# A masked maximum that scales, negates and keeps a minimum in one VectorE instruction

## The diff under test

Before, the VectorE instruction computes scores + mask, stores that and keeps the row maximum; a second one multiplies the maximum by minus the query factor; and the exponential computes exp(r_q * prob + neg_top). After, the first instruction multiplies by the column `neg_r_q` where it multiplied by 1.0, stores the negated scaled scores and keeps their minimum, which is `neg_top`; the exponential computes exp(-prob + neg_top). The buffers `r_q` and `top` and the semaphore `biased` go away, and so does the instruction that made `r_q` once a step, with the wait ahead of it.

```diff
             def softmax_exp(i, h):
-                act.wait_ge(biased, i.times(4, h + 1))
+                act.wait_ge(maxed, i.times(4, h + 1))
                 act.activation(prob[:, i.parity, h, :], prob[:, i.parity, h, :], ACT.Exp, bias=neg_top[:, h:h + 1],
-                               scale=r_q[i.parity][:, h:h + 1], accum_out=den[:, h:h + 1]).then_inc(expd, 1)
+                               scale=-1.0, accum_out=den[:, h:h + 1]).then_inc(expd, 1)
...
                 dve.wait_ge(s_done, i.times(4, h + 1))
+                if not i.first:
+                    dve.wait_ge(expd, i.times(4, h - 3))
                 held(dve, dve_held)
                 dve.tensor_tensor_reduce(prob[:, p, h, :].rearrange("p (a k) -> p a k", a=2),
                                          ps[:, BANK_S + 2 * (h % 2):BANK_S + 2 * (h % 2) + 2, 0:KEYS // 2],
-                                         mask[p][:, :].rearrange("p (a k) -> p a k", a=2), 1.0, -3.0e38, ALU.add, ALU.max,
-                                         top[:, h:h + 1]).then_inc(maxed, 1)
-                dve.wait_ge(maxed, i.times(4, h + 1))
-                if not i.first:
-                    dve.wait_ge(expd, i.times(4, h - 3))
-                dve.tensor_tensor(neg_top[:, h:h + 1], top[:, h:h + 1], neg_r_q[p][:, h:h + 1], ALU.mult).then_inc(biased, 1)
+                                         mask[p][:, :].rearrange("p (a k) -> p a k", a=2), neg_r_q[p][:, h:h + 1], 3.0e38,
+                                         ALU.add, ALU.min, neg_top[:, h:h + 1]).then_inc(maxed, 1)
...
                     dve.wait_ge(q_rms, n.times(1, 1))
-                    if i.off >= 1 or not isinstance(i.trip, int):
-                        dve.wait_ge(expd, n.times(4, -4))
-                    dve.tensor_scalar(r_q[n.parity][:, :], rms_q[:, :], SCALE, None, ALU.mult)
                     dve.tensor_scalar(neg_r_q[n.parity][:, :], rms_q[:, :], -SCALE, None, ALU.mult).then_inc(q_scaled, 1)
```

More of the change, by code:

```diff
@@ L701, in attention @@
         minus_half = sb("minus_half", [P, QPK])
-        r_q, neg_r_q = pair("r_q", [P, QPK]), pair("neg_r_q", [P, QPK])
+        neg_r_q = pair("neg_r_q", [P, QPK])
         qt_hi, qt_lo = sb("qt_hi", [P, QPK * P], F32R), sb("qt_lo", [P, QPK * P], F32R)
@@ L705, in attention @@
         v_hi, v_lo = pair("v_hi", [P, KT + 1, P], F32R), pair("v_lo", [P, KT + 1, P], F32R)
-        top, neg_top = sb("top", [P, QPK]), sb("neg_top", [P, QPK])
+        neg_top = sb("neg_top", [P, QPK])
         den, inv = sb("den", [P, QPK]), sb("inv", [P, QPK])
@@ L718, in attention @@
             sem(n) for n in ("q_copied", "kv_copied", "q_squared", "k_squared", "expd", "normed_1", "hi_done", "kc_hi_done", "kn_hi_done", "v_hi_done", "w_hi_done", "o_hi_done"))
-        lo_done, kc_lo_done, kn_lo_done, maxed, biased, inverted, normed, q_scaled, q_cos, k_cos, k_roped, o_lo_done, summed, cleared = (
-            sem(n) for n in ("lo_done", "kc_lo_done", "kn_lo_done", "maxed", "biased", "inverted", "normed", "q_scaled", "q_cos", "k_cos",
+        lo_done, kc_lo_done, kn_lo_done, maxed, inverted, normed, q_scaled, q_cos, k_cos, k_roped, o_lo_done, summed, cleared = (
+            sem(n) for n in ("lo_done", "kc_lo_done", "kn_lo_done", "maxed", "inverted", "normed", "q_scaled", "q_cos", "k_cos",
                              "k_roped", "o_lo_done", "summed", "cleared"))
```

## What the kernel has to compute

```python
q = _rmsnorm((x @ Wq.T).reshape(8, 128, 32, 128), q_norm_w)   # 32 query heads
k = _rmsnorm((x @ Wk.T).reshape(8, 128, 8, 128), k_norm_w)    # 8 key heads
v = (x @ Wv.T).reshape(8, 128, 8, 128)
q, k = _rope(q, pos), _rope(k, pos)
k_all = concatenate([k_cache[block_table], k], axis=1)        # 512 + 128 keys
v_all = concatenate([v_cache[block_table], v], axis=1)
scores = einsum('bqhd,bkhd->bhqk', q, k_all) * SCALE          # SCALE = 1/sqrt(128)
scores = where(valid, scores, -1e30)
probs = softmax(scores, axis=-1)
o = einsum('bhqk,bkhd->bqhd', probs, v_all)
out = o.reshape(8, 128, 4096) @ Wo.T
```

## Baseline

| | before |
|---|---|
| median of 3 runs | 1405.6 us (1405.55 to 1408.16) |
| span of the profiled execution | 1402.1 us |
| TensorE matmul busy | 1310.0 us, 93% |
| TensorE weight load busy | 1074.7 us, 77% |
| VectorE busy | 1134.7 us, 81% |
| ScalarE busy | 847.9 us, 60% |
| GpSimd busy | 846.5 us, 60% |
| mean granted TensorE clock | 0.985 |
| moved by DMA | 149.61 MB, 107 GB/s |

### Profiler output for the unedited kernel

The page is one execution under the profiler, slowest core; times in us unless marked ns, Lnnn a source line. Parts: engine busy times, 40 slices in busy tenths (PEclk is TensorE's granted clock), DMA queues, the critical chain, the costliest instruction groups (busy, mean ns, idle before and its releaser), DMA issues. The chain is left out here.

```text
span 1402.1 us, 28460 instructions
## 1 busy us (share of the span) xinstructions
PE 1310.0 (93%) x7280; PEld 1074.7 (77%) x7280; DVE 1134.7 (81%) x2469; ACT 847.9 (60%) x2123; POOL 846.5 (60%) x982
## 2 busy tenths in 40 slices
PE   5976999999999999999999999999999999999969
PEld 4765878778887877788787878878777777878747
DVE  6455888888888888888888888888888887889754
ACT  5224666676666667666666766666666666666610
POOL 3307666666666666667666666666666666666220
PEclk9997999999999999999999999999999999999989
DMA  7244333322333333233333323333332333332041
GB/s 280 97 136 134 109 112 112 103 96 90 108 108 112 112 103 99 88 107 108 112 112 103 98 89 107 108 112 112 103 102 87 109 105 112 112 103 76 6 124 61
DMA packets 77268, 149.61 MB, mean 107 GB/s; under 512 B 10816, under 2 KB 31680, under 8 KB 76992
## 3 DMA queue, kind: packets, MB, share of 16 engines
q1 hardware_dynamic: 64960, 115.80, 25.5%
q0 software_dynamic: 12288, 33.57, 7.5%
HBM read 138.32 MB, written 11.01 MB: 107 GB/s over the span
## 5 line engine op out<-in xcount | busy, mean ns | idle before, releaser
L891 ACT ACTIVATE prob<-prob,neg_top,r_q 128x640 f32<-128x640 f32 x256 | 235.7, 921 | 327.8 <-DVE neg_top L990 326.4
L801 POOL DMA_INDIRECT kv<-in_kv,rows x256 | 264.0, 1031 | 107.3 <-issue 54.5
L974 DVE TENSOR_TENSOR pt_lo<-ps,pt_hi 128x512 fp32r<-128x512 f32 x320 | 218.7, 683 | 31.8 <-ACT pt_hi L887 31.5
L983 DVE CUSTOM_DVE_ANT_0 prob<-ps,mask 128x640 f32<-128x640 f32 x256 | 207.6, 811 | 7.3 <-PE ps L288 2.9
L1101 PE MATMUL ps<-cst,prob 128*128 128x128 f32 x1280 | 195.6, 275 | 2.7 <-DVE prob L1003 2.2
L887 ACT ACTIVATE pt_hi<-ps 128x512 fp32r<-128x512 f32 x320 | 188.7, 590 | 12.1 <-PE ps L1101 11.4
L286 PE MATMUL ps<-w_hi,xs 128*128 (+1 forms) x512 | 181.2, 354 | 13.9 <-DVE w_lo L966 12.0
L1101 PEld LDWEIGHTS ps<-cst,prob 128*128 128x128 f32 x1280 | 154.5, 140 | 45.4 <-DVE prob L1003 11.4
L286 PE MATMUL ps<-kt_hi,qt_hi 128*128 128x320 f32 x512 | 181.5, 354 | 4.1 <-DVE top L983 3.3
L287 PE MATMUL ps<-w_lo,xs 128*128 (+1 forms) x512 | 175.0, 342 | 0.0
L288 PE MATMUL ps<-w_hi,xs 128*128 (+1 forms) x512 | 174.8, 341 | 0.0
(11 more groups left out here) (241 smaller groups left out, 3073.8 us busy)
## 6 DMA issues: line engine op xcount, KB each, us to landing
xs<-x_split SPq DMA_DIRECT2D x64, 512.0 KB, 3.3
mask<-mask_tab SPq DMA_DIRECT2D x64, 320.0 KB, 3.9
w_raw<-in_att_w SPq DMA_DIRECT2D x63, 320.0 KB, 2.9
rope<-rope_tab SPq DMA_DIRECT2D x64, 256.0 KB, 3.6
kv<-in_kv,rows POOLq DMA_INDIRECT x256, 3.0
prob<-in_att_w SPq DMA_DIRECT2D x1, 2560.0 KB, 12.9
mask_tab<-mask_part SPq DMA_DIRECT2D x8, 320.0 KB, 2.2
x<-in_x SPq DMA_DIRECT2D x2, 1024.0 KB, 8.2
```

The source lines that it names most:

```text
L801: pool.indirect_dma_start(kv[p][:, j, :], None, t["kv"], bass.IndirectOffsetOnAxis(ap=rows[p][:, j:j + 1], axis=0)).then_inc(kv_in[p], 16)
L891: act.activation(prob[:, i.parity, h, :], prob[:, i.parity, h, :], ACT.Exp, bias=neg_top[:, h:h + 1], scale=r_q[i.parity][:, h:h + 1], acc ...
L974: dve.tensor_tensor(out, ps[:, bank, 0:width], hi_part.bitcast(F32), ALU.subtract).then_inc(lo_done, 1)
L983: dve.tensor_tensor_reduce(prob[:, p, h, :].rearrange("p (a k) -> p a k", a=2), ps[:, BANK_S + 2 * (h % 2):BANK_S + 2 * (h % 2) + 2, 0:KEY ...
```

## Forecast, written ahead of the run

The prediction took TensorE as the limit in the attention loop, stalled by a late pt_lo from VectorE. Idle 36 plus longer matmuls 13 gave 49 us, of which 46 counted: 1405.6 - 46 = 1360 us, range 1346 to 1378.

## On the chip

New time over old: 0.9314, so faster.

The kernel after takes 1312.33 us (median of 5 runs, 1298.99 to 1313.26), against 1405.6 us before (median of 5 as well): ratio 0.9314, 95% interval 0.9284 to 0.9344. It is 93 us faster; 46 had been forecast. The profiled execution of the kernel after is the one of 1298.99 us, with a mean granted TensorE clock of 0.992; the four others had 0.984 to 0.987 (before: 0.985), so the spans of the two profiles differ by 12 us more than the medians do. Inside the attention both profiles show a clock of 1.00, and the steps are compared there.

What follows compares the result with a forecast made beforehand.

Steps and rivals of the forecast that it cites:

- two ends that fell together: VectorE's product of head 0 ends at 695.50 us, GpSimd's w_lo at 695.48, so the product waits for memory access, not arithmetic.
- The path: Head 0's exponential starts only at 695.54 us; q_raw, q_a and pt_lo follow, then TensorE's stall at 699.69.
- 1.2 us for `q_raw`, `q_a` and `pt_lo`: Without the product, these three come some 1.2 us earlier, as the query projection ends on TensorE near 695.0 us.
- 36 + 13 = 49 us as the ceiling: Third matmuls of value products: 36.0 us idle plus 42 ns x 320 = 13 us longer duration; at most 49 us.
- that TensorE had little else to give: TensorE, 966 us busy of 1000: beyond 49 us it would have to run denser than its rows show.
- The masked maximum was expected to keep its time: On VectorE, the 811 ns masked maximum only takes a column where it took a constant.
- The rival: Column operand puts the masked maximum into contention with GpSimd, 1.6 us once a step more; near 1412 us; slower 0.04.

## Looking back

### Why the prediction had the cause right and the size wrong

**The main cause.** The kernel after is 93 us faster (1405.6 to 1312.3 us) mainly because the small product of head 0, on VectorE with two SBUF inputs, no longer waits until GpSimd's operation `w_lo` has ended. With the removed products put back and only their form changed, the factor read as a column, the kernel took 1319.4 us, and each product took 0.21 us instead of 0.16 to 2.06. With the change made for head 0 alone it took 1319.5 us; with the change made for heads 1 to 3 alone, 1368.1 us. The wait was argued beforehand from two ends that fell together (695.48 and 695.50 us); in the whole kernel before, 62 of the 64 products of head 0 end 25 to 29 ns after `w_lo`. The Trainium skill, "SBUF — State Buffer", section "Who interferes with whom", states that a VectorE instruction with two SBUF inputs contends with a GpSimd instruction that reads SBUF, and that one with at most one SBUF input, outside two-port modes, does not. The traces agree in that the product with two inputs was held and the one with a column was not (212 to 219 ns in all 256 issues).

**The path.** The prediction said that the delay reaches TensorE through the exponential of head 0, with `q_raw`, `q_a` and `pt_lo` behind it. That chain did move. The times are counted from the first value matmul of a step. In the kernel before the exponential started 0.71 us after it, in the kernel after 0.84 us ahead of it. `pt_lo` of the third value product (tile 2) ended at 4.83 us in the one and at 2.67 in the other; unstalled, the matmul that needs it starts at 4.48 us. The prediction had counted 1.2 us for `q_raw`, `q_a` and `pt_lo`. `q_raw` came 1.4 us earlier, but `q_a` ended 2.5 us earlier, because it also took 0.69 us and not 1.76.

Two kernels made from the kernel after took the path apart. With the exponential of head 0 alone held until `w_lo` had ended, it took 1367.1 us, 55 us more than the kernel after; with the product kept on VectorE but nobody waiting for it, 1322.5 us, 10 us more. So a late exponential is the larger part, with `q_a` behind `q_b` again as one of its consequences. But its 55 us were not paid at the value products. The exponential started at 0.18 us there and not at 0.71, `pt_lo` ended at 4.23 us, still in time, and of 0.93 us more in a step 0.33 us lay ahead of the transpose of `k_a`, 0.30 us between the scores of head 0 and the query projection, and 0.12 us ahead of the output product. The other 28 us of the 93 are in neither run, and how they divide was not measured.

**The step that failed: 36 + 13 = 49 us as the ceiling, of which 46 counted.** It priced a stall by the idle column plus the longer duration of the stalled matmul. From start to start the two stalls of a step cost 0.55 and 0.56 us, 1.11 x 62 = 69 us in all. The 20 us between are overlap: unstalled value matmuls start 0.23 us apart although each reads 0.39 to 0.40 us, so a stalled one that started 0.39 us late showed 0.22 us of idle time. The idle column begins only when the matmul before has ended.

**The second step that failed: that TensorE had little else to give.** It rested on 966 us busy of 1000. In the same stretch after, busy time rose by 3% and matmuls by 8.7%. Another 0.37 us a step, some 23 us, came mostly from short waits near the ends of the step: ahead of the transposes of `prob`, ahead of the output product, and between the scores of head 0 and the query projection. By the program these are waits on the normalised probabilities, on `ot_hi` and on the sum that frees a PSUM bank; the waits listed for TensorE named only a part of them. 69 + 23 = 92 us is the whole gain. The range of 1346 to 1378 us was narrow because of this supposed ceiling.

**Two smaller points.** The masked maximum was expected to keep its time; it went from 811 to 880 ns with the column operand, 0.28 us a step, and VectorE had room for it. That `q_a` would fall from 1.76 to 0.69 us was not foreseen. Before, `q_b` on GpSimd began at 697.11 us in the step read, while VectorE was busy with the probabilities of head 0 until 697.33; after, VectorE was done with them at 703.56 and `q_a` began at 703.67, 0.03 us ahead of `q_b`. This new order is not the main cause: the kernel with the product's form changed kept `q_a` at 1.74 us and took 1319.4 us. Forced behind the end of `q_b` in the kernel after, `q_a` cost 17.5 us (1329.85 us).

**The rival.** That the column operand would put the masked maximum itself into the contention, at 1.6 us once a step, did not happen: in the 196 issues between 300 and 1150 us it stayed between 0.87 and 0.89 us, and 147 of them ran beside a GpSimd operation of over 0.6 us.

**Still open.** The last 7 us, from 1319.4 to 1312.3, may be the four products of 0.21 us, the 97 ns of each exponential, or the order of `q_a` and `q_b`; no run separates them. Most of them lie between the transposes of `prob` and the output product, 0.45 against 0.36 us a step.

### What to carry to other kernels

A tiny VectorE instruction that takes 0.16 us at one place and 1.6 us at another was here not slow work but a wait inside the instruction. Compare its end with the ends of GpSimd's operations, and read its factor as a column operand or fold it into a neighbour. Price a TensorE stall from start to start, against the same product unstalled, and never by the idle column or by how full the busy share is. And follow the delayed engine's whole queue: the exponential's lateness cost time at `pt_lo` in one kernel and at `k_a` in another.

### What the runs showed of the hardware that was not expected

- The wait goes either way. `q_b` on GpSimd took 1.33 us on average when it began first, and `q_a` on VectorE 1.78; when VectorE began 0.03 us ahead, `q_a` took 0.69 us and `q_b` 1.80.
- The start in the profile does not tell which of the two will be held. In 33 of the 45 steps between 300 and 1150 us of the kernel before, the product of head 0 began ahead of `w_lo`, by up to 0.12 us, and still ended 25 to 29 ns after it.
- The product with its factor as a column operand was not held at all: 212 to 219 ns over 256 issues, some of them begun while `w_lo` ran.
- The fused masked maximum costs 69 ns more with a column than with a constant (880 against 811 ns), while the exponential costs 97 ns less with a constant scale (824 against 921 ns).
- Busy time is a poor measure of room on TensorE: 966 us of 1000 busy still held 8.7% more matmuls at the same granted clock of 1.00.
